# Local attention layers: VectorE copies five of eight turned heads, and its passes over a projection change their order

## The chip, the cores and the metric

The kernel runs on all eight NeuronCores of one Trainium2 chip, one launch. Each core computes half of the tokens of one batch element. The metric is the device time of the slowest core, in microseconds (us). A core has five engines that run their own instruction lists and wait for each other by semaphores: TensorE (PE; its weight loads are listed as PEld), VectorE (DVE), ScalarE (ACT), GpSimd (POOL) and SyncE (SP), which issues the DMAs. Matmul results land in PSUM, everything else lies in SBUF.

## The reference

A decoder in float32: self-attention, cross-attention, a mixture of eight experts, again attention and cross-attention, and at the end six layers of local attention with a gated feed-forward step. The change is in these six layers:

```python
def attn_layer(x, Wqkv, qs, ksc, Wo):            # x: b, 256, 128; 16 heads of 64
    q, k, v = split(x @ Wqkv, 3)                 # by head
    q = l2norm(q) * qs;  k = l2norm(k) * ksc     # t / max(norm(t), 1e-12)
    q = q * cos * scale + rotate_half(q) * sin * scale
    k = k * cos / scale + rotate_half(k) * sin / scale
    out = local_attention(q, k, v)               # window 32, softmax(8 q k + mask) v
    return out @ Wo
for i in range(6):
    x = attn_layer(shift_tokens(x), ...) + x
    x = ffn_layer(shift_tokens(x), ...) + x      # layernorm, a * gelu(gate) @ W2 + b2
```

shift_tokens moves the second half of the features by one token.

## The kernel before

A core holds two tiles of 128 tokens. Six layers by two tiles make twelve groups g = 2 * layer + p, p the tile: p = 0 in even groups, p = 1 in odd ones. In a group the attention of one tile (`core`) runs in eleven slots, and around it, by tables of slots (`side`), the other tile's end of attention and feed-forward step ("tail") and then its projections for the next group ("projection"). All engines walk the same loop, `local_layers`, each with its own functions, so what an instruction waits behind on its engine is the order of slots: BEFORE, the core's first part, AMID, the core's second part, AFTER. Ahead of group 0 stands one round of projections alone, behind group 11 one tail.

A group has eight units; unit u holds two of the sixteen heads, 128 columns. The steps, with their lines:

- projections 0 to 5 (`PROJ`: keys and queries of the first half, values of the first half, then the same of the second half), each a matmul of 128x512 into one of two PSUM banks in turn, `PS[0]` and `PS[1]` (L1313). Projection v + 2 needs the bank of v. TensorE has 0 and 1 after slot 5, 2 after slot 6, 3 after slot 7, 4 amid slot 8 and 5 at its end.
- ScalarE squares a normed projection (0, 1, 3, 4) out of the bank (L1547) and copies the values (2 and 5, L1541).
- VectorE makes four passes over a normed projection, in this order: the sum of the squares by head (L1866), the turned product, raw with halves swapped times a table (L1870), for the queries (1 and 4) the clamp of both sums at 1e-24 (L1878), and the straight product, raw times a table (L1882), which signals `f_t1`. Both products read the bank; the sum and the clamp work in SBUF. VectorE has 0 ahead of mask 6 in slot 6, 1 behind it, 3 and 4 in slot 8.
- ScalarE's norm step ("nr", L1530 and L1532) makes the inverse norms from the clamped sums; it is amid slot 7 and after slot 8's work, in slot 9, followed by projection 5's copy.
- GpSimd adds the two products (L936), waiting for `f_t1`, and scales by the inverse norms (L943).
- heads: TensorE turns keys and queries of unit u by a transpose (L1197) into one of three turning banks `TR` (L1233 and L1241 use them too); ScalarE copies the 128x256 result to `QKT` (L1462) and signals `f_pt`. Units 2 to 7 are turned in slots 0 to 5, units 0 and 1 in slot 10 of the group before.
- scores of two units (L1221), in slots 0, 2, 4, 6; VectorE's mask with maximum (L1794); ScalarE's probabilities (L1482); TensorE's turn of them (L1241), ScalarE's copy (L1499), product with the values (L1255); VectorE's reciprocal and normalising (L1805, L1809), turn (L1233), copy (L1490).
- tail: Wo (L1268), addition (L1821), centring (L1275), square (L1505), variance (L1279), the inverse root (L1508, L1510), "out" and "aff" (L1829, L1832), feed-forward matmuls (L1287), gelu with its table loads (L1516, L1518), product (L1839), second matmul (L1293), addition (L1844), and "xs", the shifted input of the next projections (L1851 to L1858).

The turning banks are handed on in the order of a list, `JOBS`; `f_pt` counts copies in that order, so job j waits for `f_pt` at j - 2.

Of the kernel before, what the change touches and what calls it, by code (L numbers as in the profile page):

```python
# [19 lines left out]
ALU = mybir.AluOpType  # L20
AXX = mybir.AxisListType.X

P = 128
# [113 lines left out]
def decoder(nc, xT, cst, vec, hv, wa, rel, ctxT, ctxN, wb, cen, we1, we2, wd, we, lvec, wfq, scl, wfo, wf1, wf2, out):  # L137
    with ExitStack() as ctx:
# [3 lines left out]
        def sem(name):  # L142
            return ctx.enter_context(nc.semaphore(name))
# [153 lines left out]
        for z in (MOE[:, 0:NWF], WF1B):  # L297
# [47 lines left out]
        f_tab, f_qp, f_sq, f_red, f_t1, f_add, f_n1, f_ln, f_n2, f_km, f_va, f_set, f_zero = (  # L345
            sem(f"f_{n}") for n in "tab qp sq red t1 add n1 ln n2 km va set zero".split())
        f_s, f_mx, f_e, f_t, f_pt, f_o, f_rc, f_on, f_g, f_a, f_ge, f_hh, f_out = (
            sem(f"f_{n}") for n in "s mx e t pt o rc on g a ge hh out".split())
# [277 lines left out]
        def fturn(eng, q, layer, name):  # L626

            if at(layer, name):
                eng.wait_ge(tile[q], at(layer, name))

        def edge(layer):

# [323 lines left out]
        def _(pe):  # L956
# [232 lines left out]
            def core(g, p, layer, slot, amid):  # L1189
                def heads_of(g, p, u):  # L1190

                    j = job_of(g, "qk", u)
                    pe.wait_ge(f_km, len(NORMED) * g + (2 if u < CH // 2 else 4))
                    if j >= 3:
                        pe.wait_ge(f_pt, j - 2)
                    for i, w in enumerate((1, 0)):
                        last = nc.tensor.transpose(TR[j % 3][:, i * P:(i + 1) * P], KQN4[:, p, w, u * P:(u + 1) * P], ident)  # L1197
                    last.then_inc(f_t, 1)

                if (g, slot) == (0, 0):  # L1200
                    heads_of(0, 0, 0)
                    heads_of(0, 0, 1)
                if slot + 2 < CH:
                    heads_of(g, p, slot + 2)
                if slot == AHEAD and g + 1 < 2 * DEPTH:
                    heads_of(g + 1, 1 - p, 0)
                    heads_of(g + 1, 1 - p, 1)
                if slot < UNITS and slot % 2 == 0:


                    k, n = slot // 2, unit(g, slot)
                    seg = (P, SEGF)[p]
                    pe.wait_ge(f_pt, job_of(g, "qk", 2 * k + 1) + 1)
                    if n >= 2:
                        pe.wait_ge(f_mx, n)
                    for i in range(2):
                        q0 = (2 * k + i) * 416
                        k0 = q0 + P + (WIN, P)[p]
                        for r in range(2):
                            rows = slice(DH * r, DH * r + DH)  # L1220
                            last = nc.tensor.matmul(PQ[:, r, i * seg:(i + 1) * seg], QKT[rows, q0:q0 + P],  # L1221
                                                    QKT[rows, k0:k0 + seg], start=True, stop=True)
                            if i == 1:
                                last.then_inc(f_s, 1)
                amid()
                if slot >= 4 and slot % 2 == 0:

                    k = slot // 2 - 2
                    j = job_of(g, "o", k)
                    pe.wait_ge(f_on, g * UNITS // 2 + k + 1)  # L1230
                    pe.wait_ge(f_pt, j - 2)
                    for i in range(2):
                        last = nc.tensor.transpose(TR[j % 3][:, i * P:(i + 1) * P], ONF[:, k % 2, i, :], ident)  # L1233
                    last.then_inc(f_t, 1)
                if 1 <= slot <= UNITS:
                    u = slot - 1
                    n, j = unit(g, u), job_of(g, "p", u)
                    pe.wait_ge(f_e, n + 1)
                    pe.wait_ge(f_pt, j - 2)
                    for i, c in enumerate((P, 3 * P) if p == 0 else range(0, 4 * P, P)):  # L1240
                        last = nc.tensor.transpose(TR[j % 3][:, i * P:(i + 1) * P], PF3[:, n % 3, c:c + P], ident)  # L1241
                    last.then_inc(f_t, 1)
                if 2 <= slot < UNITS + 2:

                    u = slot - 2
                    (k, r), n = divmod(u, 2), unit(g, u)
                    pe.wait_ge(f_pt, job_of(g, "p", u) + 1)
                    pe.wait_ge(f_va, len(VALUES) * g + (1 if u < UNITS // 2 else 2))
                    if u % 2 == 0 and n:
                        pe.wait_ge(f_on, g * UNITS // 2 + k)  # L1250
                    for j in range(2):
                        c = (2 * j + r) * (DH + 1)
                        terms = [(j, layer % 2)] if p == 0 else [(2 * j, layer % 2), (2 * j + 1, 2)]
                        for i, buf in terms:
                            last = nc.tensor.matmul(OB[:, c:c + DH + 1], PTF4[:, n % 2, i, :], VF4[:, buf, 4 * k + 2 * j + r, :],  # L1255
                                                    start=(i == terms[0][0]), stop=(i == terms[-1][0]))
                    last.then_inc(f_o, 1)

            def tail_step(name, q, layer):
                fo, f1, f2 = WF[layer % 2][1:]  # L1260
                if name == "wo":
                    fturn(pe, q, layer, name)
                    pe.wait_ge(f_pt, job_of(2 * layer + q, "o", UNITS // 2 - 1) + 1)
# [68 lines left out]
        def _(act):  # L1332
# [121 lines left out]
            def core(g, p, layer, slot, amid):  # L1454
# [10 lines left out]
                if (g, slot) == (0, 0):  # L1465
                    heads_of(0, 0, 0)
                    heads_of(0, 0, 1)
                if slot + 2 < CH:
                    heads_of(g, p, slot + 2)
                if slot == AHEAD and g + 1 < 2 * DEPTH:  # L1470
                    heads_of(g + 1, 1 - p, 0)
# [93 lines left out]
        def _(dve):  # L1565
# [217 lines left out]
            dve.wait_ge(f_set, 1)  # L1783

            def core(g, p, layer, slot, amid):
                if slot < UNITS:
                    n = unit(g, slot)
                    seg = (P, SEGF)[p]
# [57 lines left out]
            def project(q, layer, v):  # L1846
                gp = 2 * layer + q
                if v == "xs":

                    fturn(dve, q, layer, "xs")  # L1850
                    nc.vector.tensor_copy(XS3[0:DH, q, :], YF3[0:DH, q, 1:P + 1])  # L1851
                    if q == 0:
                        nc.vector.tensor_scalar(BND[DH:P, 1:2], YF3[DH:P, 0, P:P + 1], flag[DH:P, :], None, ALU.mult)
                    else:

                        dve.wait_ge(tile[0], at(layer, "xs") + 1)
                        nc.vector.tensor_copy(XS3[DH:P, 1, 0:1], BND[DH:P, 1:2])
                    nc.vector.tensor_copy(XS3[DH:P, q, 1:P], YF3[DH:P, q, 1:P]).then_inc(tile[q], 1)  # L1858
                    return
                w, c = PROJ[v]  # L1860
                m = len(NORMED) * gp + NORMED.index(v)
                raw = PS[(v + 1) % 2]
                dve.wait_ge(f_sq, m + 1)
                if v == 0 and gp >= 2:
                    dve.wait_ge(f_n2, 2 * gp - 2)
                nc.vector.tensor_reduce(NSQ[:, m % 8, :], SQF3[:, m % 2, :].rearrange("p (h k) -> p h k", k=DH), AXX, ALU.add).then_inc(f_red, 1)  # L1866
                if m >= 2:
                    dve.wait_ge(f_add, m - 1)

                nc.vector.tensor_tensor(T2F3[:, m % 2, :].rearrange("p (h s k) -> p h s k", s=2, k=DH // 2),  # L1870
                                        raw[:, :].rearrange("p (h s k) -> p h s k", s=2, k=DH // 2)[:, :, ::-1, :],
                                        TAB5[:, layer, 2 * (1 - w) + 1, q, :].rearrange("p (s k) -> p s k", s=2).unsqueeze(1)
                                        .to_broadcast([P, 8, 2, DH // 2]), ALU.mult)
                if w:
# [145 lines left out]
```

## Time and profile before

| what | value |
|---|---|
| median of 3 runs | 807.54 us (807.12 to 807.75) |
| profiled run | 808.07 us |
| span of its slowest core, core 6 | 806.3 us (cores: 799.4 to 806.3) |
| even group g = 4 (577 to 604 us), busy | PE 23.25, DVE 16.19, ACT 19.44, POOL 8.98 us of 27.00 |
| odd group g = 5 (604 to 632.9 us), busy | PE 27.58, DVE 17.03, ACT 21.63, POOL 9.25 us of 28.90 |
| last stretch (772 to 806 us), busy | PE 25.72, DVE 9.87, ACT 17.19 us of 34.00 |

A row of the timeline gives start and duration, engine, line, operation, what it writes and reads by the program's names, shapes, and in brackets the idle time of the engine before it with what ended that. Passes of one engine overlap by a little, so the start of the next can lie ahead of the end of the one before. The local layers run from about 457 us to the end. The granted TensorE clock was 1.00, the upper level of 2.4 GHz, in both groups of the table.

### The profile page before, as it was taken

The numbers are of one execution on the slowest core, as the hardware profiler recorded it, in microseconds if no ns is written. First come the engines' busy times: TensorE is split into PE (matmuls) and PEld (weight loads), VectorE is DVE, ScalarE is ACT, GpSimd is POOL, SyncE is SP. The second block draws the span as 40 slices with busy tenths as digits, with TensorE's granted clock in tenths as the row PEclk, the third lists the DMA queues.
The fourth block names the chain that finished last, engine by engine and source line by source line (L and its number), as shares of the span: only waits on it lengthen the run. The fifth ranks groups of instructions, "written<-read, shape, count | busy, mean of one in ns | idle before, by whom it ended". The sixth has DMA issues, their size and how long they took to land.

```text
span 806.3 us, 12516 instructions; the slowest of 8 cores (799.4 to 806.3 us)
## 1 busy us (share of the span) xinstructions
PE 701.6 (87%) x4116; PEld 470.8 (58%) x4116; DVE 422.1 (52%) x1373; ACT 479.2 (59%) x1224; POOL 170.9 (21%) x134
## 2 busy tenths in 40 slices
PE   3799788789988999999977678989989989989985
PEld 1466556546773444443464447767658757767675
DVE  1477777554532423323773355665665566556551
ACT  2577878744553644433313257687677768767763
POOL 0344141030000000000050043422431342244130
PEclk9999989999999999999998899999999999999998
DMA  8900000084000000003000302012012030100000
GB/s 246 289 2 1 2 2 1 2 253 155 1 1 0 1 0 1 0 0 132 1 1 1 131 2 79 1 54 79 2 59 75 1 132 2 45 11 1 1 2 3
DMA packets 13270, 35.70 MB, mean 44 GB/s; under 512 B 1812, under 2 KB 9496, under 8 KB 11800
## 3 DMA queue, kind: packets, MB, share of 16 engines
q1 hardware_dynamic: 13208, 34.91, 13.6%
q8 instruction: 34, 0.56, 0.3%
q14 instruction: 28, 0.23, 0.1%
HBM read 34.84 MB, written 0.07 MB: 43 GB/s over the span
## 4 chain that ended last, share of the span: by engine, by line
PE 56%; DVE 20%; ACT 15%; issue 7%; DMA 1%; SPq 0%; ACTq 0%; DVEq 0%
PE pq L1079 7%; PE pr L1069 7%; PE pq L1028 3%; PE ps L396 3%; PE ps L1268 3%; PE pq L1221 3%; DVE CTX L1882 3%; PE pq L1104 3%; PE pq L674 3%; DVE CTX L1870 3%; DVE stat L1866 3%; ACT REL L1482 2%; PE ps L708 2%; PE ps L1287 2%; PE pr L1255 2%
## 5 line engine op out<-in xcount | busy, mean ns | idle before, releaser
L936 POOL TENSOR_TENSOR CTX<-CTX 128x512 f32<-128x512 f32 x48 | 61.0, 1271 | 231.8 <-DVE CTX L1882 231.8
L1482 ACT ACTIVATE REL<-REL,stat 128x128 f32<-128x128 f32 (+1 forms) x192 | 68.9, 406 | 45.4 <-DVE stat L1794 45.1
L1371 ACT ACTIVATE WORK<-WORK,small 128x256 f32<-128x256 f32 x128 | 63.8, 499 | 25.8 <-DVE small L1635 25.7
L1255 PEld LDWEIGHTS pr<-CTX,REL 128*128 128x128 f32 x576 | 72.6, 191 | 9.4 <-issue 5.3
L1255 PE MATMUL pr<-CTX,REL 128*128 128x65 f32 x576 | 77.2, 270 | 0.8
L1394 ACT ACTIVATE WORK<-pq,VEC 128x512 f32<-128x512 f32 x64 | 43.5, 688 | 50.7 <-PE pq L1079 50.7
L1794 DVE CUSTOM_DVE_ANT_0 REL<-pq,CST 128x128 f32<-128x128 f32 (+1 forms) x192 | 49.7, 302 | 34.3 <-PE pq L1221 33.9
L1635 DVE CUSTOM_DVE_ANT_0 WORK<-pq,REL 128x256 f32<-128x256 f32 x128 | 48.6, 418 | 26.9 <-PE pq L998 26.8
L1079 PE MATMUL pq<-WORK,MOE 128*128 128x512 f32 x128 | 60.5, 608 | 1.1 <-DVE WORK L1662 1.1
L1069 PE MATMUL pr<-WORK,MOE 128*128 128x512 f32 x128 | 58.6, 595 | 0.0
L921 POOL TENSOR_TENSOR WORK<-WORK,stat 128x2048 f32<-128x2048 f32 x2 | 7.2, 3622 | 231.6 <-DVE stat L1722 231.6
L943 POOL TENSOR_TENSOR CTX<-CTX,stat 128x512 f32<-128x512 f32 x48 | 49.1, 1044 | 4.8 <-ACT stat L1532 4.8
L1010 PE MATMUL pr<-CST,WORK 128*128 128x128 f32 x256 | 40.7, 285 | 9.8 <-ACT CTX L1379 6.2
L1313 PE MATMUL ps<-MOE,CTX 128*128 128x512 f32 x72 | 38.6, 647 | 11.9 <-DVE CTX L1882 9.1
L1866 DVE TENSOR_REDUCE stat<-CTX 128x8 f32<-128x512 f32 x48 | 32.7, 681 | 29.3 <-ACT CTX L1547 29.3
L882 POOL TENSOR_TENSOR KM<-QKA,CST 128x1024 fp32r<-128x1024 f32 x16 | 30.1, 1898 | 76.7 <-DVE QKA L494 55.2
L1010 PEld LDWEIGHTS pr<-CST,WORK 128*128 128x128 f32 x256 | 32.3, 147 | 22.3 <-ACT WORK L1371 12.9
L1313 PE MATMUL ps<-WORK,CTX 128*128 128x512 f32 x72 | 36.7, 619 | 6.4 <-DVE CTX L1882 6.0
L1079 PEld LDWEIGHTS pq<-WORK,MOE 128*128 128x128 f32 x128 | 24.1, 193 | 28.5 <-issue 28.3
L1069 PEld LDWEIGHTS pr<-WORK,MOE 128*128 128x128 f32 x128 | 23.8, 190 | 27.3 <-issue 27.0
L998 PE MATMUL pq<-KM,QKA 128*128 128x512 f32 x64 | 39.1, 614 | 0.1
L1221 PE MATMUL pq<-CTX 64*128 64x160 f32 (+1 forms) x384 | 36.7, 310 | 1.7 <-ACT CTX L1462 1.2
(258 smaller groups left out, 1517.1 us busy)
## 6 DMA issues: line engine op xcount, KB each, us to landing
MOE<-in_wfq SPq DMA_DIRECT2D x3, 1536.0 KB, 8.8
WORK<-in_wfq SPq DMA_DIRECT2D x3, 1536.0 KB, 9.1
MOE<-in_we SPq DMA_DIRECT2D x2, 2048.0 KB, 13.7
CTX<-in_ctxT SPq DMA_DIRECT2D x1, 3202.0 KB, 27.1
REL<-in_rel SPq DMA_DIRECT2D x1, 3072.0 KB, 18.1
CTX<-in_ctxN SPq DMA_DIRECT2D x4, 768.0 KB
REL<-in_wd SPq DMA_DIRECT2D x1, 2048.0 KB, 22.4
MOE<-in_wfo SPq DMA_DIRECT2D x3, 512.0 KB, 4.5
```

The source lines that it names most:

```text
L936: nc.gpsimd.tensor_tensor(dst, dst, T2F3[:, m % 2, :], ALU.add).then_inc(f_add, 1)
L943: nc.gpsimd.tensor_tensor(heads, heads, NRC[:, m % 8, :].unsqueeze(2).to_broadcast([P, 8, DH]), ALU.mult).then_inc(f_km, 1)
L1010: last = nc.tensor.transpose(PR[u % 2][:, (2 * i + k) * P:(2 * i + k + 1) * P], NPA4[:, u % 4, i, k * P:(k + 1) * P], ident)
L1069: last = nc.tensor.matmul(PR[u % 2][:, :], W2M[:, u % NE, j, :], HM4[:, u % 2, j, :], start=(j == 0), stop=(j == FT - 1))
L1079: nc.tensor.matmul(PQ[:, j, :], W1M[:, u % NE, j * P:(j + 1) * P], XE3[:, u % 2, :], start=True, stop=True).then_inc(c_h, 1)
L1221: last = nc.tensor.matmul(PQ[:, r, i * seg:(i + 1) * seg], QKT[rows, q0:q0 + P], QKT[rows, k0:k0 + seg], start=True, stop=True)
L1255: last = nc.tensor.matmul(OB[:, c:c + DH + 1], PTF4[:, n % 2, i, :], VF4[:, buf, 4 * k + 2 * j + r, :], start=(i == terms[0][0]), stop=(i ...
L1313: nc.tensor.matmul(PS[(v + 1) % 2][:, :], XS3[:, q, :], WF[layer % 2][0][:, w0:w0 + 512], start=True, stop=True).then_inc(f_qp, 1)
L1371: last = nc.scalar.activation(NPA4[:, u % 4, i, :], NPA4[:, u % 4, i, :], ACT.Exp, scale=-1.0, bias=small[:, 240 + 2 * (u % 4) + i:241 + 2 ...
L1482: last = nc.scalar.activation(PF3[:, n % 3, c:c + seg], NSF[:, n % 3, r * seg:(r + 1) * seg], ACT.Exp, bias=NMX[:, n % 3, r:r + 1], scale= ...
L1794: last = nc.vector.tensor_tensor_reduce(out=NSF[:, n % 3, i * seg:(i + 1) * seg], in0=PQ[:, n % 2, i * seg:(i + 1) * seg], in1=mask, scale ...
L1866: nc.vector.tensor_reduce(NSQ[:, m % 8, :], SQF3[:, m % 2, :].rearrange("p (h k) -> p h k", k=DH), AXX, ALU.add).then_inc(f_red, 1)
```

## The change

In units 2 to 6 the copy of the turned head goes from ScalarE to VectorE, as the first thing of `core` in slots 0 to 4, with a semaphore of its own, `f_pd`; who waits for a turning bank looks up which of the two to wait for. In VectorE's `project` the two products come first, then the sum, then the clamp. The small boundary product of "xs" (L1853) comes after the copies and signals `f_bnd`.

```diff
+        def by_dve(job):
+            return job[1] == "qk" and 2 <= job[2] <= 6
+        def turned(j):
+            who = by_dve(JOBS[j])
+            return (f_pt, f_pd)[who], sum(by_dve(z) == who for z in JOBS[:j + 1])
...
-                        pe.wait_ge(f_pt, j - 2)
+                        pe.wait_ge(*turned(j - 3))
...
-                    pe.wait_ge(f_pt, job_of(g, "qk", 2 * k + 1) + 1)
+                    for i in range(2):
+                        pe.wait_ge(*turned(job_of(g, "qk", 2 * k + i)))
...
-                if slot + 2 < CH:
+                if slot + 2 < CH and not by_dve((g, "qk", slot + 2)):
                     heads_of(g, p, slot + 2)
...
             def core(g, p, layer, slot, amid):
+                if slot + 2 < CH and by_dve((g, "qk", slot + 2)):
+                    u = slot + 2
+                    j, step = job_of(g, "qk", u), P + WIN + P * p
+                    dve.wait_ge(f_t, j + 1)
+                    if g:
+                        dve.wait_ge(f_s, unit(g - 1, u // 2 * 2 + 1) + 1)
+                    nc.vector.tensor_copy(QKT[:, u * 416:u * 416 + 2 * step].rearrange("p (w t) -> p w t", w=2)[:, :, 0:P],
+                                          TR[j % 3][:, 0:2 * P].rearrange("p (w t) -> p w t", w=2)).then_inc(f_pd, 1)
...
                 dve.wait_ge(f_sq, m + 1)
-                if v == 0 and gp >= 2:
-                    dve.wait_ge(f_n2, 2 * gp - 2)
-                nc.vector.tensor_reduce(NSQ[...], SQF3[...], AXX, ALU.add).then_inc(f_red, 1)
                 if m >= 2:
                     dve.wait_ge(f_add, m - 1)
+                if layer:
+                    dve.wait_ge(f_t, job_of(gp - 2, "qk", UNITS - 1) + 1)
                 nc.vector.tensor_tensor(T2F3[...], raw[...], TAB5[...], ALU.mult)
+                nc.vector.tensor_tensor(KQN4[...], raw[...], TAB5[...], ALU.mult).then_inc(f_t1, 1)
+                if v == 0 and gp >= 2:
+                    dve.wait_ge(f_n2, 2 * gp - 2)
+                nc.vector.tensor_reduce(NSQ[...], SQF3[...], AXX, ALU.add).then_inc(f_red, 1)
                 if w:
                     two = NSQ[:, m % 8 - 1:m % 8 + 1, :]
                     dve.wait_ge(f_red, m + 1)
                     nc.vector.tensor_scalar(two, two, 1e-24, None, ALU.max).then_inc(f_n1, 1)
-                if layer:
-                    dve.wait_ge(f_t, job_of(gp - 2, "qk", UNITS - 1) + 1)
-                nc.vector.tensor_tensor(KQN4[...], raw[...], TAB5[...], ALU.mult).then_inc(f_t1, 1)
```

## Rows read from the trace of the kernel before

**Rows 1.** The page: busy time by engine; the chain that ended last.

```profile
PE 701.6 (87%) x4116; PEld 470.8 (58%) x4116; DVE 422.1 (52%) x1373; ACT 479.2 (59%) x1224; POOL 170.9 (21%) x134
...
PE 56%; DVE 20%; ACT 15%; issue 7%; DMA 1%; SPq 0%; ACTq 0%; DVEq 0%
```

**Rows 2.** Timeline of VectorE, second half of the even group.

```profile
594.54 0.68 DVE L1866 TENSOR_REDUCE stat<-CTX 128x8 f32<-128x512 f32 x1
...
595.74 0.16 DVE L1878 TENSOR_SCALAR stat<-stat 128x16 f32<-128x16 f32 x1
...
596.41 0.28 DVE L1794 CUSTOM_DVE_ANT_0 REL<-pq,CST 128x128 f32<-128x128 f32 x1
...
598.88 0.69 DVE L1866 TENSOR_REDUCE stat<-CTX 128x8 f32<-128x512 f32 x1 [1.42 <-ACT CTX L1547]
...
601.87 0.28 DVE L1878 TENSOR_SCALAR stat<-stat 128x16 f32<-128x16 f32 x1
602.06 0.68 DVE L1882 TENSOR_TENSOR CTX<-ps,TAB 128x512 f32<-128x512 f32 x1
```

**Rows 3.** Timeline of GpSimd in the same stretch: the additions.

```profile
596.58 1.27 POOL L936 TENSOR_TENSOR CTX<-CTX 128x512 f32<-128x512 f32 x1 [1.02 <-DVE CTX L1882]
...
600.84 1.27 POOL L936 TENSOR_TENSOR CTX<-CTX 128x512 f32<-128x512 f32 x1 [0.57 <-DVE CTX L1882]
...
602.82 1.27 POOL L936 TENSOR_TENSOR CTX<-CTX 128x512 f32<-128x512 f32 x1 [0.70 <-DVE CTX L1882]
```

**Rows 4.** Timeline of ScalarE in the same stretch.

```profile
596.95 0.69 ACT L1482 ACTIVATE REL<-REL,stat 128x128 f32<-128x128 f32 x2 [0.56 <-DVE stat L1794]
...
602.18 0.22 ACT L1530 ACTIVATE stat<-stat 128x16 f32<-128x16 f32 x1 [2.24 <-DVE stat L1878]
...
603.12 0.65 ACT L1462 ACTIVATE CTX<-pq 128x256 f32<-128x256 f32 x2
```

**Rows 5.** Timeline of TensorE at the end of the even group.

```profile
600.82 1.12 PE L1313 MATMUL ps<-MOE,CTX 128*128 128x512 f32 x2 [1.45 <-DVE CTX L1882]
...
603.64 0.41 PE L1197 MATMUL pq<-CST,CTX 128*128 128x128 f32 x2
603.98 0.81 PE L1221 MATMUL pq<-CTX 64*128 64x160 f32 x8
```

**Rows 6.** Groups by form, 485 us to the end: busy, mean ns of one | idle.

```profile
L1462 ACT ACTIVATE CTX<-pq 128x256 f32<-128x256 f32 x59 | 22.0, 380 | 6.4 <-PE pq L1197 6.3
...
L1809 DVE TENSOR_TENSOR REL<-pr,stat 128x256 f32<-128x256 f32 x46 | 19.5, 424 | 1.6
```

**Rows 7.** Timeline at the end of the odd group.

```profile
630.96 0.21 ACT L1530 ACTIVATE stat<-stat 128x16 f32<-128x16 f32 x1 [1.63 <-DVE stat L1878]
...
632.88 0.71 PE L1221 MATMUL pq<-CTX 64*128 64x128 f32 x8
```

**Rows 8.** Timeline of the projections ahead of group 0 and its first scores.

```profile
461.15 1.26 POOL L936 TENSOR_TENSOR CTX<-CTX 128x512 f32<-128x512 f32 x1 [33.36 <-DVE CTX L1882]
...
462.09 0.36 DVE L1878 TENSOR_SCALAR stat<-stat 128x16 f32<-128x16 f32 x1
...
469.83 0.38 PE L1221 MATMUL pq<-CTX 64*128 64x128 f32 x2 [1.22 <-ACT CTX L1462]
```

**Rows 9.** Timeline of ScalarE behind the gelu's table load, even group.

```profile
588.53 0.38 ACT L1462 ACTIVATE CTX<-pr 128x256 f32<-128x256 f32 x1
...
588.81 0.68 ACT L1482 ACTIVATE REL<-REL,stat 128x128 f32<-128x128 f32 x2
```

**Rows 10.** Timeline of slot 3 in the odd group.

```profile
609.36 0.32 DVE L1794 CUSTOM_DVE_ANT_0 REL<-pq,CST 128x160 f32<-128x160 f32 x1
...
609.85 0.08 DVE L1794 DVE_READ_ACCUMULATOR2_ANT stat<- 128x1 f32 x1
...
610.38 0.38 PE L1197 MATMUL pr<-CST,CTX 128*128 128x128 f32 x2
...
611.57 0.35 DVE L1829 SCALAR_TENSOR_TENSOR WORK<-ps,LV,WORK 128x128 f32<-128x128 f32 x1
```

More of the change, by code:

```diff
@@ L344, in decoder @@
             sem(f"d_{n}") for n in "p va kp kr mx sub e sum rc w wv wd add ot oe wo res".split())
[L345 to L348, printed above, removed]
+        f_tab, f_qp, f_sq, f_red, f_t1, f_add, f_n1, f_ln, f_n2, f_km, f_va, f_set, f_zero, f_bnd = (
+            sem(f"f_{n}") for n in "tab qp sq red t1 add n1 ln n2 km va set zero bnd".split())
+        f_s, f_mx, f_e, f_t, f_pt, f_pd, f_o, f_rc, f_on, f_g, f_a, f_ge, f_hh, f_out = (
+            sem(f"f_{n}") for n in "s mx e t pt pd o rc on g a ge hh out".split())
         ld_fq, ld_fo, ld_f1 = ([sem(f"ld_{n}{z}") for z in range(2)] for n in ("fq", "fo", "f1"))
@@ L1230, in core @@
                     pe.wait_ge(f_on, g * UNITS // 2 + k + 1)
-                    pe.wait_ge(f_pt, j - 2)
+                    pe.wait_ge(*turned(j - 3))
                     for i in range(2):
@@ L1238, in core @@
                     pe.wait_ge(f_e, n + 1)
-                    pe.wait_ge(f_pt, j - 2)
+                    pe.wait_ge(*turned(j - 3))
                     for i, c in enumerate((P, 3 * P) if p == 0 else range(0, 4 * P, P)):
@@ L1246, in core @@
                     (k, r), n = divmod(u, 2), unit(g, u)
-                    pe.wait_ge(f_pt, job_of(g, "p", u) + 1)
+                    pe.wait_ge(*turned(job_of(g, "p", u)))
                     pe.wait_ge(f_va, len(VALUES) * g + (1 if u < UNITS // 2 else 2))
@@ L1262, in tail_step @@
                     fturn(pe, q, layer, name)
-                    pe.wait_ge(f_pt, job_of(2 * layer + q, "o", UNITS // 2 - 1) + 1)
+                    pe.wait_ge(*turned(job_of(2 * layer + q, "o", UNITS // 2 - 1)))
                     pe.wait_ge(ld_fo[layer % 2], 16 * (layer // 2 + 1))
@@ L1851, in project @@
                     nc.vector.tensor_copy(XS3[0:DH, q, :], YF3[0:DH, q, 1:P + 1])
[L1852 to L1856, printed above, removed]
+                    if q:
+                        dve.wait_ge(f_bnd, layer + 1)
                         nc.vector.tensor_copy(XS3[DH:P, 1, 0:1], BND[DH:P, 1:2])
                     nc.vector.tensor_copy(XS3[DH:P, q, 1:P], YF3[DH:P, q, 1:P]).then_inc(tile[q], 1)
+                    if q == 0:
+                        nc.vector.tensor_scalar(BND[DH:P, 1:2], YF3[DH:P, 0, P:P + 1], flag[DH:P, :], None, ALU.mult).then_inc(f_bnd, 1)
                     return
@@ L1863, in project @@
                 dve.wait_ge(f_sq, m + 1)
-                if v == 0 and gp >= 2:
-                    dve.wait_ge(f_n2, 2 * gp - 2)
-                nc.vector.tensor_reduce(NSQ[:, m % 8, :], SQF3[:, m % 2, :].rearrange("p (h k) -> p h k", k=DH), AXX, ALU.add).then_inc(f_red, 1)
                 if m >= 2:
                     dve.wait_ge(f_add, m - 1)
+                if layer:
+                    dve.wait_ge(f_t, job_of(gp - 2, "qk", UNITS - 1) + 1)
                 nc.vector.tensor_tensor(T2F3[:, m % 2, :].rearrange("p (h s k) -> p h s k", s=2, k=DH // 2),
@@ L1873, in project @@
                                         .to_broadcast([P, 8, 2, DH // 2]), ALU.mult)
+                nc.vector.tensor_tensor(KQN4[:, q, w, c * 512:(c + 1) * 512].rearrange("p (h k) -> p h k", k=DH),
+                                        raw[:, :].rearrange("p (h k) -> p h k", k=DH),
+                                        TAB5[:, layer, 2 * (1 - w), q, :].unsqueeze(1).to_broadcast([P, 8, DH]), ALU.mult).then_inc(f_t1, 1)
+                if v == 0 and gp >= 2:
+                    dve.wait_ge(f_n2, 2 * gp - 2)
+                nc.vector.tensor_reduce(NSQ[:, m % 8, :], SQF3[:, m % 2, :].rearrange("p (h k) -> p h k", k=DH), AXX, ALU.add).then_inc(f_red, 1)
                 if w:
```

3 lines of the change are left out of this document (removed).

## The prediction, made before the changed kernel ran

> **What bounds the kernel now.** I read the page first [rows 1]: no engine but TensorE is near full over the span, and the chain that ended last runs half through TensorE and a third through VectorE and ScalarE. So no sum of busy times gives an answer; the change is worth what it does to the waits of the local layers (from about 457 us to the end), which its lines touch.
>
> There I took one even group (577 to 604 us) and one odd (604 to 633) and followed each engine. The second half of a group is a loop of three engines. VectorE works through projection 0, mask 6, projection 1 and mask 7 [rows 2]; the probabilities of unit 7 on ScalarE wait for that mask (0.56 us idle, released by VectorE) [rows 4]; then come norm step, copy and square of projection 3 on ScalarE, on which VectorE's first pass over projection 3 waits (1.42 us idle, released by ScalarE) [rows 2]. At its end stands the group boundary: VectorE's clamp of projection 4 (L1878) releases ScalarE's norm step (L1530, idle 2.24 us until then), and behind that, in ScalarE's order, come projection 5's copy and the copies of heads 0 and 1 of the next group [rows 4], without which TensorE can't turn head 2 and start the scores [rows 5]. Everything of the next group, Wo first, is queued behind those scores.
>
> How tight is that? In the even group the clamp ends at 601.87 + 0.28 = 602.15 [rows 2] and the scores start at 603.98 [rows 5]: 1.83 us later. ScalarE alone needs: copy of head 0 done at 603.12 + 0.38 = 603.50, which is 1.35 after the clamp [rows 4, 6]; 0.05 to the turn of head 2, and 0.34 from that turn to the scores [rows 5]: 1.74. The slack is 0.09. In the odd group the norm step starts at 630.96, so its clamp ended at about 630.93 (0.03 between them, as in the even one), and the scores start at 632.88: 1.95, slack 0.21 [rows 7].
>
> **The sum last: order alone.** VectorE's passes over a projection follow each other at a pitch of 0.60: from the first pass of projection 3 at 598.88 to the clamp at 601.87 are five passes in 2.99 [rows 2]; one lasts 0.68. Before, the order is sum, turned product, (clamp), straight product; after, turned product, straight product, sum, (clamp). Counted from the first pass of projection 3, the clamp ended at 3.27 (602.15 - 598.88). Now the sum of projection 4 is the sixth pass: it starts at 2.99, ends at 3.67, and the clamp, which waits for it, runs from about 3.71 to 3.87, as it lasts 0.16 by itself [rows 2]. That is 0.60 later. For projection 1 the stretch from first pass to mask 7 was 596.41 - 594.54 = 1.87; now two pitches, a sum waited for (0.68 + 0.04) and 0.08 of clamp make 2.00: 0.13 more.
>
> **The sum last: the clamp meets GpSimd.** The clamp isn't always 0.16 long. It is 0.16 in projection 1, when GpSimd has nothing, and 0.28 in projection 4, which begins at 601.87 while GpSimd's addition of projection 3 runs from 600.84 to 602.11 [rows 2, 3]: it ends 0.04 after it. Ahead of group 0 the clamp takes 0.36 and ends at 462.45, 0.04 after an addition that ends at 462.41 [rows 8]. Different lengths, the same distance to GpSimd's end: I read that the clamp stands still until the addition is over. The new order puts it into such an addition each time: the straight product releases the addition 0.08 after its end (602.06 + 0.68, 602.82) [rows 2, 3], this lasts 1.27, and the clamp is issued 0.6 after that product's end.
> With the straight product of projection 4 ending at 2.39 + 0.68 = 3.07, the addition ends at 3.07 + 0.08 + 1.27 = 4.42 and the clamp at 4.46: 1.19 later than before. In projection 1 the product ends at 1.28, the clamp at 2.67, and mask 7 starts 0.09 ahead of its end (as 602.06 against 602.15): 2.58 against 1.87, 0.71 more.
> Its price thus lies between order alone (0.60 and 0.13) and the full wait (1.19 and 0.71). I take the full wait.
>
> The Trainium skill, "SBUF — State Buffer", section "Who interferes with whom", says that a VectorE tensor_scalar in a two-port mode and a GpSimd instruction exclude each other for a whole instruction, whoever is first. The other reading of the rows, that the clamp is merely some 0.2 us slower beside GpSimd, would give a sum of about +10 us; by the page's rule it is the +19 below. The trace agrees with the rule in the two stretched rows' ends; no row yet shows a clamp that meets the whole of an addition.
>
> **The copies.** Five turned heads a group leave ScalarE (0.38 each) and go to VectorE; the nearest VectorE row with the same 128x256 from PSUM takes 0.42 [rows 6]. Each copy waits for TensorE's turn of its head, and behind it in VectorE's order stand the mask of the slot and the normalising of outputs, on which ScalarE's probabilities and TensorE wait. Heads 2, 3 and 4 cost nothing: while they are copied, VectorE would wait for the scores, or the mask that they push back (that of unit 1) feeds probabilities after which ScalarE waits for the next scores anyway. Without that cover each costs one pitch of a copy, about 0.33 (0.42 less the 0.09 by which passes overlap). Heads 5 and 6 count.
> Even groups: after the gelu's table load ScalarE copies head 6 at 588.53 and starts the probabilities at 588.81 [rows 9]: 0.28 comes off; head 5's copy just ahead of the gelu is another 0.28 at most, but its mask now stands behind VectorE's copy. Bounds 0 and 0.56, taken 0.45 earlier at projection 0.
> Odd groups: head 5 is turned until 610.76; VectorE, which had done mask 3 from 609.36, now copies until 611.2 and then masks for 0.57 (as from 609.36 to 609.85 + 0.08), started a little ahead, to 611.7, with the small boundary product behind; "out" (L1829) stood at 611.57 [rows 10] and goes to about 611.86. That 0.29 goes through the feed-forward step; head 6 on ScalarE gives some back. Bounds -0.28 and +0.29, taken +0.20.
> In the last group, without tail or projection, the masks behind VectorE's copies cost about one copy's pitch: +0.25. The boundary product moved behind xs and the added waits on TensorE I count as nothing: up to 0.1 of a group either way, inside the bounds above.
>
> **What is gained by the early products.** Projection 5 on TensorE waited 1.45 for projection 3's straight product [rows 5] and gets its bank 0.6 earlier; its copy on ScalarE, however, stands behind the norm step, so this gain buys waiting.
>
> **The sum**, at the start of scores of the next group:
> - even group: -0.45 + 0.71 + (1.19 - 0.09) = +1.36; five of them (2 to 10): +6.8
> - group 0, without tail: 0.71 + 1.10 = +1.8
> - odd groups 1 to 9: 0.20 + 0.71 + (1.19 - 0.21) = +1.89, five: +9.45
> - ahead of group 0 the scores start at 469.83, released by ScalarE [rows 8], so no slack: +1.19, less 0.2 (projection 3 starts earlier by that, the freed bank giving 0.9 and the norm step behind the blocked clamp taking 0.7): +1.0
> - last group: +0.25
> Together +19.3. The profiled run took 808.07 (span 806.3 and 1.8 around it), 0.5 above the median of 807.54; on the median: 827.
>
> **Rivals.** (0.2% of the time, 1.6 us, is about what a measurement of this kernel can tell from no change.)
> - The clamp does not wait for GpSimd (order alone, or slower by 0.2). For it: no row shows a long wait. Order alone: even -0.45 + 0.13 + 0.51 = +0.19, odd 0.20 + 0.13 + 0.39 = +0.72, group 0 +0.64, last +0.25, ahead of group 0 nothing: +5.4, so 813; with 0.2 for each clamp on its paths +10, so 818. Chance 0.14.
> - Faster: the boundary hangs on the bank that projection 5 waits for and not on the norm step; then each of 11 groups gets up to 0.6 back and even groups 0.45: -6.6 - 2.3, so about 799. It decides where the norm step has more slack than its delay, at least 0.60; the rows give 0.09 and 0.21 [rows 4, 5, 7], and the idle time ahead of the norm step is put down to the clamp. Chance 0.09.
> - No change: order alone, and odd groups and group 0 gain 0.45 by the copies as the even ones do: 5.4 - 5 x 0.65 - 0.45 = +1.7, so 809. For it stand only the bounds of the copies. Chance 0.05.
> - The forecast, full wait, between 822 and 831 (the copies' bounds move it by -3 and +3): 0.72.
> Range 812 to 832: it takes in the first rival. Faster 0.09, same 0.05, slower 0.86.
>
> **What would show it.** Right: L1878 twice a group at about 0.6 to 0.8 us, ending just behind a GpSimd L936; L1530 at the boundary later against the first pass of projection 3 by 1.2; even and odd groups longer by 1.4 and 1.9; L1462 on ScalarE in the next group's heads 0 and 1 the releaser of the scores. Wrong: clamps of 0.16 to 0.3 (then the first rival), or a boundary set by TensorE's L1313. It is wrong, too, if VectorE's copies hold up masks more than 0.3 a group.

## The result: 842.5 us, 4.5% slower, and the profile after

| | before | after |
|---|---|---|
| median | 807.19 us (10 runs, 801.97 to 830.10) | 842.54 us (9 runs, 839.23 to 847.13; a tenth took 838.76) |
| ratio, 95% interval | | 1.0451 (1.0421 to 1.0481) |
| profiled execution, its span | 808.07, 806.3 | 842.54, 840.8 (core 0; the others 831.8 to 837.6) |

The forecast was 827, 812 to 832. The sign was right, and the loss is 35 us where 19 to 20 were forecast. In most executions made for the experiments, the kernel before included, some cores took some 20 us or more longer (in the profiled ones they reached the local layers that late, and 826 to 828 us are the medians of the kernel before there), so the experiments are compared by stages that begin with the local layers, and by whole times only where no core was late.

The page of the changed kernel, to set beside [rows 1]: the busy times, the chain that ended last, and the clock granted to TensorE in 40 slices of the span.

```profile
PE 719.2 (86%) x4116; PEld 484.4 (58%) x4116; DVE 459.3 (55%) x1433; ACT 459.2 (55%) x1164; POOL 171.0 (20%) x134
...
PE 58%; DVE 19%; ACT 14%; issue 8%; DMA 0%; SPq 0%; ACTq 0%; DVEq 0%
...
PEclk9999999999989999999988899999879999999997
```

VectorE is 37 us busier and ScalarE 20 less, as was to be expected of 60 copies (x1373 to x1433, x1224 to x1164) and longer clamps. TensorE has the same 4116 matmuls, yet it is busy for 17.6 us more. That is the first sign that something is amiss with the forecast: no matmul was added, so the same ones took longer.

**The clamp and the copies.** Groups by form on VectorE from 485 us (busy time, mean ns of one | idle time ahead):

```profile
L1901 DVE TENSOR_SCALAR stat<-stat 128x16 f32<-128x16 f32 x22 | 16.5, 749 | 0.8
...
L1802 DVE COPY CTX<-pq 128x256 f32<-128x256 f32 x37 | 15.6, 421 | 21.7 <-PE pq L1206 21.4
```

The clamp lasts 0.74 to 0.76 us each time; before it was 0.16 or 0.28 [rows 2], and 0.36 ahead of group 0 [rows 8]. A head copy takes VectorE 0.421, as the nearest row had it (0.424 [rows 6]).

**The boundary.** Timeline of core 1 at the end of the first odd group (start, duration, engine; in brackets the idle time ahead and what ended it), which answers to [rows 2, 4, 5]:

```profile
517.89 0.75 DVE L1901 TENSOR_SCALAR stat<-stat 128x16 f32<-128x16 f32 x1
...
521.36 0.69 DVE L1887 TENSOR_TENSOR CTX<-ps,TAB 128x512 f32<-128x512 f32 x1 [1.68 <-ACT CTX L1557]
...
525.06 0.75 DVE L1901 TENSOR_SCALAR stat<-stat 128x16 f32<-128x16 f32 x1
...
525.84 0.21 ACT L1540 ACTIVATE stat<-stat 128x16 f32<-128x16 f32 x1 [3.27 <-DVE stat L1901]
...
526.40 0.44 PE L1243 MATMUL pr<-CST,REL 128*128 128x128 f32 x2 [1.30 <-DVE REL L1827]
...
526.78 0.65 ACT L1472 ACTIVATE CTX<-pq 128x256 f32<-128x256 f32 x2
...
527.29 0.41 PE L1206 MATMUL pq<-CST,CTX 128*128 128x128 f32 x2 [0.46 <-ACT CTX L1472]
...
527.63 0.71 PE L1231 MATMUL pq<-CTX 64*128 64x128 f32 x8
...
528.28 2.05 PE L1278 MATMUL ps<-REL,MOE 128*128 128x128 f32 x16
```

And GpSimd's additions in the same stretch of the same core, for [rows 3]:

```profile
517.35 1.27 POOL L945 TENSOR_TENSOR CTX<-CTX 128x512 f32<-128x512 f32 x1 [1.01 <-DVE CTX L1891]
...
524.51 1.26 POOL L945 TENSOR_TENSOR CTX<-CTX 128x512 f32<-128x512 f32 x1 [0.52 <-DVE CTX L1891]
```

Add start and duration. The additions end at 518.62 and 525.77, the clamps at 518.64 and 525.81. Each clamp is issued some 0.55 into an addition and ends 0.02 to 0.04 behind it. From the first pass of projection 3 to the end of the second clamp are 525.81 - 521.36 = 4.45; the prediction said 4.46, and before it was 3.27. The norm step follows within 0.03, and behind it stand ScalarE's head copies, which release the turn of head 2 and so the scores. All of this is as forecast.

Now read TensorE's brackets: it idles 1.30 ahead of the turn of outputs (the o-turn, L1243) and 0.46 ahead of the head turn. The first wait is ended by VectorE's normalising (L1827), which stands behind the clamp in VectorE's order, the second by ScalarE's copy. Before, the o-turn waited 0.57 at the end of the even group and 0.29 at the end of the odd one, and the head turn showed no wait (core 6):

```profile
603.34 0.44 PE L1233 MATMUL pr<-CST,REL 128*128 128x128 f32 x2 [0.57 <-DVE REL L1809]
...
632.30 0.44 PE L1233 MATMUL pq<-CST,REL 128*128 128x128 f32 x2 [0.29 <-DVE REL L1809]
```

Wo's 16 matmuls take 2.05 on core 1. Now the boundary one group earlier, on core 0:

```profile
492.42 0.21 ACT L1540 ACTIVATE stat<-stat 128x16 f32<-128x16 f32 x1 [3.48 <-DVE stat L1901]
...
492.98 0.44 PE L1243 MATMUL pq<-CST,REL 128*128 128x128 f32 x2 [1.74 <-DVE REL L1827]
...
493.88 0.41 PE L1206 MATMUL pq<-CST,CTX 128*128 128x128 f32 x2 [0.45 <-ACT CTX L1472]
...
494.96 3.52 PE L1278 MATMUL ps<-REL,MOE 128*128 128x128 f32 x16
```

The idle time is 1.74 and 0.45, and Wo's 16 matmuls take 3.52: the same work, 1.5 us longer. Windows of 1 us over them on core 0 (stretch, length, then busy time and count of PE, PEld, DVE, ACT and POOL, granted clock, DMA share and GB/s) tell why:

```profile
494.00:495.00 1.00, 1.00 (x11) 0.66 (x10) 0.42 (x1) 0.28 (x2) 1.00 (x2) 1.00 1.01 418
495.00:496.00 1.00, 1.00 (x8) 1.00 (x7) 0.58 (x4) 0.33 (x1) 0.16 (x1) 0.64 0.65 270
496.00:497.00 1.00, 1.00 (x7) 1.00 (x7) 0.00 (x0) 0.42 (x2) 0.00 (x0) 0.50 0.03 12
...
499.00:500.00 1.00, 1.00 (x11) 0.80 (x9) 0.81 (x5) 0.15 (x1) 0.00 (x0) 1.00 0.00 0
```

The granted clock goes from 1.00 to 0.50, that is from 2.4 to 1.2 GHz, between 1 and 2 us behind the idle time, stays there to about 499 and comes back. TensorE is fully busy throughout, so busy time alone shows nothing. The Trainium skill, "TensorE: Matmul & The Clock Gate", Part 1, says that TensorE's clock has these two states and that the hardware picks one by how busy the engine has been lately; the trace agrees in the two levels, 1.00 and 0.50, and in the idle time ahead of the fall.

The groups of core 0 by windows (from one Wo to about the next; the columns as above) show where this happens:

```profile
495.00:527.60 32.60, 29.40 (x207) 23.72 (x205) 20.01 (x70) 19.89 (x49) 9.05 (x9) 0.95 0.03 10
527.60:556.20 28.60, 23.30 (x158) 16.60 (x156) 19.31 (x70) 17.86 (x49) 9.15 (x9) 1.00 0.23 83
556.20:589.50 33.30, 30.08 (x206) 24.16 (x204) 20.03 (x70) 19.84 (x49) 9.39 (x9) 0.92 0.03 10
589.50:620.90 31.40, 27.82 (x158) 20.21 (x156) 19.41 (x70) 17.84 (x49) 9.14 (x8) 0.83 0.20 70
...
653.80:682.50 28.70, 23.40 (x159) 16.66 (x157) 19.31 (x70) 17.86 (x49) 9.26 (x9) 1.00 0.25 82
682.50:713.50 31.00, 27.80 (x207) 22.11 (x205) 19.94 (x70) 19.88 (x49) 9.09 (x9) 1.00 0.03 11
```

A group that keeps 1.00 takes 31.0 (odd) or 28.6 to 28.7 (even). Those at 0.95, 0.92 and 0.83 take 1.6, 2.3 and 2.7 more. Before, on core 6:

```profile
492.90:521.70 28.80, 27.48 (x207) 22.13 (x205) 17.02 (x65) 21.68 (x54) 9.15 (x9) 1.00 0.14 52
521.70:548.80 27.10, 23.35 (x159) 16.80 (x157) 16.18 (x65) 19.41 (x54) 9.09 (x9) 1.00 0.14 44
```

So there are two losses: a steady one of about 2.2 and 1.5 a group, which the waits explain, and an uneven one in some groups, at a lower clock, which they don't: 1.6 to 2.7 in the three shown, and up to 2.9 on other cores. Of the 88 stretches from one Wo to the next on the eight cores 59 run below 1.00; in the kernel before none does.

Ahead of group 0, core 1 has the plainest case, for [rows 8]:

```profile
466.55 0.74 DVE L1901 TENSOR_SCALAR stat<-stat 128x16 f32<-128x16 f32 x1
...
469.05 1.23 PE L1231 MATMUL pq<-CTX 64*128 64x128 f32 x8 [3.09 <-ACT CTX L1472]
```

TensorE waits 3.09 for its first scores, where it waited 1.22; eight scores then take 1.23, where at the full clock they take 0.71 (527.63 above).

The trace of the kernel before has the same loss in small at this place, on two cores from which the prediction took no row. Core 3, from its first scores to its first Wo:

```profile
465.00:489.00 24.00, 20.28 (x124) 13.82 (x124) 13.99 (x57) 15.27 (x47) 10.05 (x10) 0.93 0.08 22
```

It waits 1.22 for its scores as core 6 does, but its clock is 0.93 there, and the stretch takes 24.0 where core 6 needs 23.0.

### The profile page after: what moved, and what is told of

Same layout as the page of the kernel before. It is cut to its first block, busy times and chain, and to the rows that moved or that the text cites. A ratio compares the mean times of both kernels' runs of the same rounds, so it can differ in the third digit from the quotient of the medians.

```text
span 840.8 us, 12553 instructions; the slowest of 8 cores (831.8 to 840.8 us)
## 1 busy us (share of the span) xinstructions
PE 719.2 (86%) x4116; PEld 484.4 (58%) x4116; DVE 459.3 (55%) x1433; ACT 459.2 (55%) x1164; POOL 171.0 (20%) x134
## 4 chain that ended last, share of the span: by engine, by line
PE 58%; DVE 19%; ACT 14%; issue 8%; DMA 0%; SPq 0%; ACTq 0%; DVEq 0%
PE pq L1088 7%; PE pr L1078 6%; PE ps L1278 4%; PE pq L1231 3%; DVE stat L1896 3%; PE pr L1265 3%; PE pq L1037 3%; PE ps L396 3%; PE ps L1323 3%; PE pq L1113 3%; PE pq L683 3%; DVE CTX L1891 2%; PE ps L717 2%; PE ps L1297 2%; ACT WORK L1381 2%
## 5 line engine op out<-in xcount | busy, mean ns | idle before, releaser
L1265 PE MATMUL pr<-CTX,REL 128*128 128x65 f32 x576 | 79.2, 274 | 2.5 <-ACT REL L1509 1.4
L1887 DVE TENSOR_TENSOR CTX<-ps,TAB 128x512 f32<-128x512 f32 x48 | 33.0, 687 | 32.4 <-ACT CTX L1557 32.4
L1231 PE MATMUL pq<-CTX 64*128 64x160 f32 (+1 forms) x384 | 38.9, 323 | 4.1 <-ACT CTX L1472 3.1
L1088 PEld LDWEIGHTS pq<-WORK,MOE 128*128 128x128 f32 x128 | 24.2, 194 | 28.4 <-issue 28.2
L1231 PEld LDWEIGHTS pq<-CTX 64*128 64x128 f32 x384 | 28.2, 197 | 19.3 <-issue 12.6
```

What stands on the lines that cost most here:

```text
L1088: nc.tensor.matmul(PQ[:, j, :], W1M[:, u % NE, j * P:(j + 1) * P], XE3[:, u % 2, :], start=True, stop=True).then_inc(c_h, 1)
```

## The experiments

Three theories were held against each other. A: the waits of the prediction, and behind them a loss of TensorE's clock through the longer idle time at the boundary. B: VectorE's copies hold up masks. C: another cause of the longer groups.

A stage is measured on each core from the starts of TensorE's rows: the first projection matmul to the first scores, these to the first Wo, and from each Wo to the next. The last column is first projection to last Wo. "Odd" and "even" are the groups at the full clock, and "others to" gives the longest of those below it.

| kernel | to scores | to Wo | odd | even | last | total |
|---|---|---|---|---|---|---|
| before | 13.5–14.5 | 23.0–24.0 | 28.80 | 27.13 | 20.61 | 336.8–338.7 |
| after | 14.56 | 26.7–28.7 | 30.97, others to 33.9 | 28.67, others to 31.5 | 21.1–22.7 | 368.3–374.9 |
| e1 wait for clamp | 13.42 | 25.5–26.8 | 29.87, others to 30.8 | 27.57, others to 28.9 | 21.06 | 350.5–351.7 |
| e2 copies alone | 13.6–14.6 | 22.9–24.1 | 29.21 | 26.79 | 21.06 | 337.7–339.8 |
| e3 order alone | 14.56 | 26.3–28.6 | 30.57, others to 33.5 | 29.0, others to 31 | 20.6–22.2 | 367.6–373.5 |
| e4 filled boundary | 14.56 | 26.7 | 30.99 in all | 28.7, others to 28.8 | 21.06 | 360.7–360.9 |
| e5 filled start too | 14.58 | 24.8–25.8 | 30.99 in all | 28.7, others to 28.9 | 21.07 | 359.1–360.2 |
| e6 before, filled | 13.5–14.5 | 23.0–23.9 | 28.80 | 27.13 | 20.61 | 336.6–338.7 |
| v_a no clamp | 12.6–13.4 | 23.24 | 28.82 | 26.90, one 28.0 | 20.61 | 335.0–336.2 |
| v_b keys' products first | 11.6–13.3 | 24.2–26.1 | 28.46 | 26.90 | 20.61 | 333.3–336.2 |
| v_c and copies | 12.64–13.4 | 23.2 or 26.0 | 28.37 | 26.57 | 20.61 | 331.3–334.1 |
| v_d start as before | 12.70 | 23.2 | 28.37 | 26.56 | 20.61 | 331.3–331.5 |

**e1: the addition waits for the clamp.** GpSimd's addition of a queries' projection waits until the clamp is done, so that the two don't meet.

```
+ if w:
+     pool.wait_ge(f_n1, m // 2 + 1)
  nc.gpsimd...   # the addition
```

> GpSimd's addition of a query projection waits for the clamp (f_n1) as well; all else as in the changed kernel, so the clamp finds GpSimd idle. Theory A (the clamp stands still for a whole addition, and the longer wait of TensorE at the group boundary lets its clock drop): clamps of 0.16 us, the norm step 0.6 earlier and mask 7 0.6 earlier, groups from Wo to Wo shorter by 1.2 than the changed kernel's best ones (30.97 odd, 28.67 even), so about 29.8 and 27.5, few clock drops: 810 to 820 us. Theory B (VectorE's copies hold up the masks, the clamp is only long, not on the path): 835 to 843. Theory C (the clamp wait is the cause but the clock is not, the dips are there whatever the boundary does): groups shorter by 1.2, dips as before, 826 to 832.

Timeline of core 1, VectorE and GpSimd, at a boundary:

```profile
510.01 0.17 DVE L1903 TENSOR_SCALAR stat<-stat 128x16 f32<-128x16 f32 x1
510.33 1.27 POOL L947 TENSOR_TENSOR CTX<-CTX 128x512 f32<-128x512 f32 x1 [1.87 <-DVE stat L1903]
...
512.95 0.69 DVE L1889 TENSOR_TENSOR CTX<-ps,TAB 128x512 f32<-128x512 f32 x1 [1.39 <-ACT CTX L1559]
...
516.65 0.17 DVE L1903 TENSOR_SCALAR stat<-stat 128x16 f32<-128x16 f32 x1
516.86 0.21 ACT L1542 ACTIVATE stat<-stat 128x16 f32<-128x16 f32 x1 [2.43 <-DVE stat L1903]
516.97 1.27 POOL L947 TENSOR_TENSOR CTX<-CTX 128x512 f32<-128x512 f32 x1 [1.39 <-DVE stat L1903]
```

The clamp is 0.17 again, and first pass to clamp's end is 516.82 - 512.95 = 3.87, just what the prediction worked out for the order alone. Odd groups give back 1.10 and even ones 1.10 of the full-clock loss, where the prediction had 0.59 and 0.58, together 1.17, between order alone and the full wait. The stage falls from at least 368.3 to at most 351.7. That is 16.6 us or more, while 1.10 in group 0 and in each of ten groups and 1.14 ahead of the first scores are 13. The clock is below 1.00 in 31 of the 88 stretches between two Wo, instead of 59; only behind the first scores is it no better (0.81 to 0.87 against 0.80 to 0.88). So the meeting of clamp and addition costs what was forecast, and the shorter boundary saves clock beside it. No whole time can be compared; the stage is about 14 us longer than before, so 821 by an estimate from it, just above the 810 to 820 expected.

**e2 and e3: the two halves of the change alone.** In e2 VectorE copies the heads, and its passes (the small boundary product too) stand in their old order; in e3 the order is the new one and ScalarE copies every head.

```
e2:  sum (reduce) ahead of the turned product, as before; copies on VectorE
e3:  def by_dve(job): return False
```

> Only the five copies a group are moved to VectorE; the order of VectorE's passes is that of the kernel before. Theory A: even groups 0.45 shorter, odd ones 0.2 longer than before (27.13 and 28.80), clock full: 804 to 809 us. Theory B: most of the loss is here, 825 to 843. Theory C: as A.

> Only the order of VectorE's passes (and the small boundary product) is changed; ScalarE copies all turned heads. Theory A: even groups 27.13 + 1.8 = 28.9, odd ones 28.80 + 1.7 = 30.5 at full clock, with clock drops behind the boundary: 832 to 843 us. Theory B: 805 to 815. Theory C: 824 to 832 if the clock drops come with the copies.

Windows of an even and an odd group of e2, core 6:

```profile
515.20:542.00 26.80, 23.26 (x159) 16.82 (x156) 18.09 (x70) 18.05 (x49) 9.12 (x9) 1.00 0.19 58
542.00:571.20 29.20, 27.58 (x206) 22.12 (x204) 18.90 (x70) 20.24 (x49) 9.15 (x9) 1.00 0.10 39
```

The copies cost 0.41 in odd groups, win 0.34 in even ones and cost 0.45 in the last: with five and five groups 0.8 for the stage, and the whole time was 808.95 beside 806.88 and 808.54 of the kernel before. B falls. The order alone costs 1.77 and 1.87 at the full clock, and its stage is as long as that of the whole change (367.6 to 373.5; whole time 840.12). Copies and order add up: 0.41 + 1.77 = 2.18 and -0.34 + 1.87 = 1.53, against 2.17 and 1.54 for both. All the loss of clock comes with the order: in e2 none of the 88 stretches between two Wo is below 1.00, in e3 68 are.

**e4: the boundary filled.** TensorE turns the identity ten times, into score banks that nobody reads then, in the idle time ahead of the o-turn. Each wait of the change stays as it is; the fillers wait for the last mask, so that the banks are free.

```
+ if slot == AHEAD and g + 1 < 2 * DEPTH:
+     pe.wait_ge(f_mx, unit(g, UNITS - 1) + 1)
+     for i in range(10):
+         nc.tensor.transpose(PQ[:, i % 2, 0:P], ident, ident)
```

> The changed kernel with ten idle transposes on TensorE (the identity into score banks that nobody reads then, some 1.1 us at full clock) ahead of the turn of outputs in slot 10, where it waits for VectorE: they add no work to the result. Theory A: the clock holds, all groups at 30.97 and 28.67 or within 0.3 of it: 826 to 834 us. Theory C (the clock drops do not come from the wait at the boundary): 840 to 850, dips as in the changed kernel.

Windows of core 1, from the first scores on:

```profile
487.40:514.00 26.60, 22.52 (x134) 15.51 (x134) 17.14 (x62) 13.56 (x41) 9.86 (x9) 0.88 0.10 34
514.00:545.00 31.00, 28.88 (x216) 23.18 (x214) 19.95 (x70) 19.89 (x49) 9.08 (x9) 1.00 0.06 24
545.00:573.70 28.70, 24.48 (x168) 17.72 (x166) 19.34 (x70) 17.85 (x49) 9.26 (x9) 1.00 0.20 65
573.70:604.70 31.00, 28.85 (x216) 23.18 (x214) 19.99 (x70) 19.89 (x49) 9.08 (x9) 1.00 0.07 27
```

Of the 88 stretches between two Wo 82 now have 1.00 and the length of the best groups of the changed kernel, with ten matmuls more a group (x216 for x206). In the other six, all even groups, the clock is 0.94: there it fell behind a wait that is not filled, the 1.15 ahead of projection 5, and it was back when the scores began, so that they took only 0.1 longer. The stage is 7 to 14 us shorter (360.8), and the whole time was 831.91 instead of 842.5. Only the stretch ahead of the first Wo, most of which was not filled, is still at 0.88.

One thing that stood beside the fall on core 0 was a burst of transfers, 418 GB/s at 494 us. The same windows over the end of group 0 in e4, core 1, show the same burst with the clock at 1.00 throughout, so the burst by itself doesn't make it fall:

```profile
513.00:514.00 1.00, 1.00 (x10) 0.70 (x10) 0.42 (x1) 0.36 (x2) 1.00 (x2) 1.00 1.07 442
514.00:515.00 1.00, 1.00 (x10) 0.96 (x9) 0.58 (x4) 0.24 (x1) 0.24 (x1) 1.00 0.95 393
515.00:516.00 1.00, 1.00 (x11) 1.00 (x11) 0.00 (x0) 0.51 (x2) 0.00 (x0) 1.00 0.72 307
```

**e5: the start filled too.** e4, and 24 such turns ahead of the first scores.

```
+ if (g, slot) == (0, 0):
+     for i in range(24):
+         nc.tensor.transpose(PQ[:, i % 2, 0:P], ident, ident)
```

> The changed kernel with the ten idle transposes at each boundary and 24 more ahead of the first scores of group 0, where TensorE waits 3.1 us instead of 1.2; they add no work to the result. Theory A (idle time of TensorE ahead of the scores lets its clock drop): from the first scores to the first Wo 24.8 us, the forecast +1.8 on 23.02, instead of 26.7 with the boundary filled alone; from the first projection to the last Wo 359. Theory C (the first group's excess is a wait of its own): 26.7 again, 360.8.

From first scores to first Wo fell from 26.7 to 24.8 on core 7, which has 1.00 there, to 25.0 on five cores and 25.8 on two, with 0.93 there; the stage is 359.1 at best, on core 7. The fillers hold most of the clock there and, on seven cores, not all.

**e6, the control: the kernel before, filled** with four idle turns at the same place.

> Control: the kernel before with four idle transposes (0.5 us) at the same place of the boundary. Theory A: its clock is full there already, so the filling gives nothing: even groups 27.1, odd ones 28.8 to 29.05 (there TensorE waits only 0.3), 336.8 to 338.5 from the first projection to the last Wo. Rival (filling shortens any boundary, so that e4 says nothing on the clock): groups shorter than 27.13 and 28.80.

Nothing changes: 28.80 and 27.13, total 336.6 to 338.7, in the one run there is. Here the fillers are four, as the waits are shorter, and not the ten of e4. Idle turns are worth something only where the clock falls, and before it didn't fall at the group boundaries. With e4 this settles for A and against C.

**v_a to v_d: what the trace of the parts suggests.** If the clamp is what collides, it can go: v_a is the kernel before with no clamp, and the logarithm of the norm step reads x + 1e-24 (as its bias) instead of max(x, 1e-24). v_b then puts the products first where that costs nothing, for the keys' projections, and keeps the sum first for the queries', whose sum the norm step waits for. v_c adds VectorE's copies where they won (heads 2 to 6 in even groups, head 6 alone in odd ones). v_d is v_c with the projections ahead of group 0 in their old order.

```
v_a: act.wait_ge(f_red, 2 * m + 2)
     nc.scalar.activation(..., ACT.Ln, scale=NORM_SCALE, bias=NB2)
v_b: if w: summed()            # ahead of the products
     ...
     if not w: summed()        # behind them
v_c: by_dve: job[1] == "qk" and (job[2] == 6 or job[0] % 2 == 0 and 2 <= job[2] < 6)
v_d: if w or not gp: summed()  ...  if not w and gp: summed()
```

> The kernel before without the clamp: the logarithm of the norm step gets 1e-24 (times its scale) as a bias and waits for the sums themselves; max(x, 1e-24) becomes x + 1e-24. Theory A: VectorE's second half of a group is 0.08 (projection 1) and 0.19 (projection 4) shorter; even groups 27.13 - 0.27, odd ones 28.80 - 0.1 to -0.2 (their boundary hangs on TensorE's projection 5): 804.5 to 806.5. If the norm step's wait alone set the boundary: -0.9 a group, 797 to 800.

> As v_a, and only for the keys (projections 0 and 3) the products come first and the sum last; for the queries the sum stays first, so the sums of a pair follow each other and the norm step is not later, while the bank for projection 5 is free 0.6 earlier. Theory A: even groups 26.8 to 26.9, odd ones 28.3 to 28.6, clock full: 802 to 805.5. Rival (the earlier projections lengthen TensorE's idle time ahead of the scores and the clock drops): 808 to 818.

> As v_b, and VectorE copies the heads of units 2 to 6 in even groups, where copies alone made them 0.34 shorter, and of unit 6 only in odd ones. Theory A: even groups 26.45 to 26.6, odd ones 28.2 to 28.6: 800 to 804. Rival (clock): 806 to 816.

> As v_c, but the projections ahead of group 0 keep the sum first for the keys too, so that they aren't early there. Theory A (the first group's 26 us in v_b and v_c are the clock, dropped as TensorE waits longer for the first scores): from first scores to first Wo 23.2 on all cores, 331.4 from the first projection to the last Wo, 5.5 less than the kernel before: 801 to 803 us. Rival: 26 again, 334, 803.5 to 805.

Windows of v_d on core 2: from first scores to first Wo, an even group, an odd group.

```profile
465.80:489.00 23.20, 18.83 (x125) 12.52 (x125) 15.14 (x59) 14.16 (x42) 10.33 (x10) 1.00 0.10 30
517.50:544.10 26.60, 22.91 (x158) 16.80 (x156) 17.42 (x67) 18.44 (x50) 9.16 (x9) 1.00 0.20 67
544.10:572.50 28.40, 27.51 (x206) 22.05 (x204) 17.42 (x65) 21.27 (x52) 9.05 (x9) 1.00 0.08 33
```

Step by step: no clamp wins 0.2 in even groups, 0.9 or more ahead of the scores and nothing in odd groups, where 0.1 to 0.2 were expected, and it costs 0.2 behind the first scores; the keys' products first win 0.36 in odd groups, but cost 1 to 3 us behind the first scores, where v_b on all cores and v_c on five lose the clock again; the copies win 0.33 in even groups and 0.09 in odd ones. v_d has the clock at 1.00 in that first stretch on all cores, and its stage is 331.3 to 331.5 against 336.8 to 338.7: 5.5 to 7 us less. Of whole times v_c has one pair that can be compared, 802.51 beside 806.98 of the kernel before; v_d has none (the medians are 823.08 beside 827.51), so that its gain is shown by the stage alone.

## Why the prediction missed

**Right.** The clamp waits for the whole of GpSimd's addition (0.749, ending 0.02 to 0.04 behind it), as the prediction read from three rows and as the Trainium skill, "SBUF — State Buffer", section "Who interferes with whom", has it; e1 shows it from the other side. Clamp's end at 4.45 against 4.46. Group 0 came to +1.82 (24.84 in e5 at 1.00, less 23.02) against +1.8. The scores hang on ScalarE's head copies behind the norm step. Ahead of group 0 it came to +1.04 (14.56 - 13.52) against +1.0. The earlier bank of projection 5 bought only waiting. The rival "faster" fell by the norm step's slack, as argued.

**A little small.** At the full clock an odd group lost 2.17 against the sum's +1.89, an even one 1.54 against +1.36, the last 0.45 against +0.25. With the clock held as far as e5 does, the stage is 359.1 - 336.8 = 22.3 longer; the sum had 19.3. Some 1.8 of the difference are the copies (e2): +0.41 in odd groups, outside the bounds of -0.28 to +0.29, then -0.34 against -0.45 and +0.45 against +0.25. Whether the 0.41 are masks held up, for which the prediction named 0.3 a group as a sign of being wrong, was not measured. Some 0.7 are the order (e3): 1.77 and 1.87 against 1.69 and 1.81. There the slack of 0.09 was too large: the prediction took 0.05 from the end of ScalarE's copy to the turn of head 2, but its own rows have 0.14 (603.50 to 603.64 [rows 4, 5]), and core 1 of the changed kernel has 0.13 (527.16 to 527.29).

**Wrong: the sum has no term for TensorE's clock.** It took each matmul's duration from the trace of before and only moved its start; in group after group it added waits to TensorE's path as if a wait costs its own length. But the waits it forecast are idle time of TensorE, and at the boundary they came on top of what was there: 1.74 + 0.45 us where it was 0.57, and 3.09 ahead of group 0 where it was 1.22. Behind such a stretch the granted clock fell to 0.50 for 3 to 10 us, in many groups, and the matmuls took up to twice their time. The trace of before had a price for it, 1.0 us on cores 3 and 5 behind the same first scores, while the prediction took its rows from core 6 alone. Its own rows had two warnings: 1.22 us of idle time ahead of the first scores [rows 8], which it lengthened, and projection 5's earlier bank, of which it said that it "buys waiting", that is idle time that moves and grows.

The account for core 0 of the profiled run: 372.0 from first projection to last Wo, 35.2 more than before. Of this 22.3 are waits (e5), 1.7 clock in group 0 (e4 against e5, 360.8 and 359.1) and 11.2 clock in the other groups (372.0 - 360.8). The 359.1 is of core 7 of e5, which runs at 1.00 except for one even group, 0.1 longer, so the 22.3 are waits almost whole.

**Open.** The same boundary loses the clock in some groups and on some cores and not in others. The length of the wait alone doesn't decide it: core 0 loses the clock at 495 us behind 1.74 + 0.45 of idle time and keeps it at 682 behind the same; core 1 keeps it at 528 behind 1.30 + 0.46, and core 0 loses it at 714 behind as much:

```profile
680.51 0.44 PE L1243 MATMUL pq<-CST,REL 128*128 128x128 f32 x2 [1.74 <-DVE REL L1827]
...
682.49 2.05 PE L1278 MATMUL ps<-REL,WORK 128*128 128x128 f32 x16
...
711.59 0.44 PE L1243 MATMUL pr<-CST,REL 128*128 128x128 f32 x2 [1.30 <-DVE REL L1827]
...
713.47 3.57 PE L1278 MATMUL ps<-REL,WORK 128*128 128x128 f32 x16
```

Transfers alone don't decide it either: at 682 us they run at 393 GB/s, at 714 there are none. In e1 the wait ahead of the first scores is shorter than in the changed kernel, and the clock behind it is no better. What decides was not tried.

## What to carry to other kernels

A wait that ends up as idle time of TensorE can cost more than its length: ask of each added wait how long TensorE stands still in it, and read the granted clock in the stretch behind the nearest such row before pricing it at its own length. Where the wait can't be removed, a few idle matmuls in it are a cheap test of whether the clock is what was lost, with the kernel before, filled at the same place, as the control. Read every core of the trace of before: the loss stood there on two of them. And a small VectorE tensor_scalar on the path belongs away from GpSimd's long instructions, or out of the kernel: here the 0.16 us clamp cost about 1.1 us a group, and without it the rest of the change could be made to win.

## What the runs showed of the hardware

- TensorE's granted clock falls from 1.00 to 0.50 within a kernel that is 86% TensorE: ahead of the falls shown it had idled 1.74 + 0.45, 1.30 + 0.45 or 3.09 us, and Wo's 16 matmuls took 3.52 instead of 2.05 us. Ten idle turns of 128x128 in the wait held it at 1.00 in 82 of 88 stretches between two Wo, where 29 of 88 had it without them. Behind waits of the same length (1.74 + 0.45) it fell at one boundary and held at another.
- A 0.16 us VectorE tensor_scalar on 128x16 lasted 0.75 in the mean of 22 when issued into GpSimd's 1.27 us addition. A sum (tensor_reduce) of 128x512 was not held up in that way: in v_d, on core 2, one that began at 534.18 us, inside an addition from 533.34 to 534.61, took 0.68.
